# Weights of seven of nine matrices used as float32 in 64-column strips in a graph-attention and mixture-of-experts layer

## The chip, the cores and the metric

One core of a Trainium2 chip runs the whole layer in one launch. The metric is device time in microseconds (us). Engines are TensorE (PE; its weight loads are PEld), VectorE (DVE), ScalarE (ACT), GpSimd (POOL) and SyncE (SP), which issues most DMAs. They meet only at semaphores.

## The reference

The input is x, 96 tokens of 1024 features, with 1536 edges. All is float32.

```python
h = layernorm(x)
q, k, v = h @ wq.T + bq, h @ wk.T + bk, h @ wv.T + bv
q2, k2, v2 = heads(q @ wiq.T + biq), heads(k @ wik.T + bik), heads(v @ wiv.T + biv)   # 16 heads of 64
scores = q2 @ k2.T / 8 + mask          # mask[src, dst] = softplus(weight of the edge's type), -inf without an edge
x = x + (softmax(scores) @ v2) @ wo.T + bo
h = layernorm(x)
gate = softmax(top2(h @ Wr + br))      # 8 experts, the others get weight 0
hid[e] = gelu(h @ W1[e] + b1[e])       # 128 units each
x = x + sum_e gate[e] * (hid[e] @ W2[e] + b2[e])
```

Together W1 of all experts is one 1024 x 1024 matrix, and so is W2; with them there are nine such matrices: Wq, Wk, Wiq, Wik, Wv, Wiv, Wo, W1, W2.

## The kernel before

Each matrix is cut into four chunks of 1 MB (1.05 million bytes), 36 in all, laid out on the host in the order in which they are used (`ORDER`). SyncE loads them one after the other into a ring of eight slots; a slot is free for chunk c + 8 when chunk c has been read for the last time. Activations are kept as "feature tiles": eight tiles of 128 features on the partitions by 96 tokens.

A chunk is used in one of two ways.

A stationary chunk (`stationary_chunk`, L902; chunks 0 and 1 of Wq, all of Wiq and Wik, ten in all) is the weight operand: blocks of 128 x 128 weights are loaded as two strips of 64 columns, each strip filling one half of the array, and the 96 tokens of a feature tile stream through. The result has features on partitions again. Operands are float32, which the compiler turns into two instructions per matmul, so a chunk is 16 blocks x 2 strips x 2 = 64 matmul instructions. The ring slot is read by TensorE itself.

A split chunk (`split_chunk`, L920, and `out_split_chunk`, L946; the other 26) is the moving operand. ScalarE casts it to fp32r as `w_hi` (L406, or two halves at L422 and L425), VectorE subtracts that from the chunk to get `w_lo` (L684, or L689 and L694), into one of five buffers each. The activations are split the same way, and TensorE adds three products per feature tile, tokens as weights: hi x hi, hi x lo, lo x hi, 12 matmuls of 512 columns per chunk. The result has tokens on partitions, so ScalarE brings it out as rows (`natural_out`, L408) and TensorE transposes it back to feature tiles (`natural_transposed`, L994) for Wq's second half, Wk and Wv. For attention the split of the heads' sum is `attention_hi` and `attention_lo`.

After Wo the residual is added as rows of 1024 features per token (`first_residual`, L781) with sums in the same instruction, the mean taken off on VectorE (L827), the rows transposed to feature tiles and split (L831, L539), and the variance summed by ScalarE (L545). The reciprocal deviation is a power on GpSimd (L391). W1's result, again rows, is scaled and given its bias (`hidden`, L863), passes gelu and is weighed by the gate on ScalarE (L465, L471), transposed and split (`hidden_lo`) for W2. TensorE runs small filler matmuls (`keep_warm`) around the second layer norm. VectorE adds x1 to W2's result, and SyncE stores it in three parts.

The edge mask is made on the side: key matmuls (L1023), a count of later edges with the same key (L633), one-hot rows on VectorE and GpSimd (L386, 12 instructions), cell matmuls (L1039).

Every engine runs its own list of work in the order in which it is written in the program; nothing is reordered between items of one engine. So the order around the change is the order of calls in each engine's block: in TensorE's block the chunks 0 to 35 with small work between them, in VectorE's and ScalarE's the splits placed by hand between evacuations, softmax and gates.

## Time and profile before

| | us |
|---|---|
| median of the two runs shown | 133.37 (133.01 and 133.74) |
| the profiled execution | 133.81 |
| its span in the profile | 132.1 |

The span runs from the first to the last instruction in the profile, and 1.71 us of the execution lie around it. Engine time in the profile is of this one execution. Matmuls overlap; the end of a matmul is modelled, so the distance from one start to the next tells more than a duration.

### The profile page before, as it was taken

Reading aid. Unit: us, or ns where it says so; the run is one execution under the profiler, and the core shown is the slowest. Engines: PE = TensorE matmul, PEld = TensorE weight load, DVE = VectorE, ACT = ScalarE, POOL = GpSimd, SP = SyncE. Lnnn points to the kernel's source line nnn. Section 1 sums busy time; section 2 is a strip of 40 time slices with the busy share of each in tenths; the row PEclk is TensorE's granted clock in tenths of the full one; section 3 lists DMA queues with packets and bytes.
Section 4 is the critical chain, followed back from the end, with each engine's and each line's share of the span. In section 5 each row is a group of like instructions: output and inputs, shape, how many; then the busy total and the mean of one; then the engine's idle time right before and its main releaser. Section 6 shows DMA issues by size and latency. Waiting matters only on the chain.

```text
span 132.1 us, 2924 instructions
## 1 busy us (share of the span) xinstructions
PE 124.7 (94%) x1209; PEld 97.9 (74%) x1209; DVE 102.6 (78%) x178; ACT 81.3 (62%) x129; POOL 24.4 (18%) x46
## 2 busy tenths in 40 slices
PE   6999999699999999979989999999999999999992
PEld 2589897477776887966967777676978787668881
DVE  0371999980998398788499779998897998979871
ACT  3043867233993304647995288899892997897700
POOL 7201090699920000000000000000000077000000
PEclk9999999999999999999999999999999999999999
DMA  4999999989999999999999999999999200000012
GB/s 112 412 434 422 407 421 432 429 328 387 429 432 414 373 324 417 419 419 419 377 228 272 318 359 419 422 422 422 422 417 404 99 5 0 0 2 0 0 41 78
DMA packets 6720, 40.08 MB, mean 303 GB/s; under 512 B 1242, under 2 KB 1690, under 8 KB 2100
## 3 DMA queue, kind: packets, MB, share of 16 engines
q1 hardware_dynamic: 6068, 38.48, 73.3%
q10 hardware_dynamic: 640, 1.43, 4.5%
q8 instruction: 9, 0.15, 0.4%
q14 instruction: 3, 0.02, 0.1%
HBM read 39.51 MB, written 0.39 MB: 302 GB/s over the span
## 4 chain that ended last, share of the span: by engine, by line
issue 54%; DMA 11%; POOL 10%; PE 9%; DVE 6%; POOLq 4%; ACT 3%; SPq 2%; DVEq 0%
DMA ring<-weights 11%; POOL hid_all L386 10%; POOLq L70 4%; PE acc L938 2%; PE acc L941 2%; PE acc L940 2%; DVE w_lo L689 2%; SPq L334 1%; DVE w_lo L694 1%; ACT hid_all L471 1%; ACT w_hi L422 1%; PE stat L940 1%; PE stat L938 1%; PE stat L941 1%; ACT hid_all L465 1%
## 5 line engine op out<-in xcount | busy, mean ns | idle before, releaser
L684 DVE TENSOR_TENSOR w_lo<-ring,w_hi 128x2048 fp32r<-128x2048 f32 x14 | 31.8, 2284 | 2.7 <-ACT w_hi L406 2.7
L406 ACT CAST w_hi<-ring 128x2048 fp32r<-128x2048 f32 x14 | 26.3, 1903 | 0.0
L938 PE MATMUL acc<-w_hi,a_hi 128*96 128x512 f32 (+1 forms) x48 | 18.5, 385 | 0.0
L941 PE MATMUL acc<-w_hi,a_lo 128*96 128x512 f32 (+1 forms) x48 | 18.0, 376 | 0.0
L940 PE MATMUL acc<-w_lo,a_hi 128*96 128x512 f32 (+1 forms) x48 | 17.9, 373 | 0.0
L391 POOL TENSOR_TENSOR rstd_n<-rscr_n,mhalf 96x1 f32<-96x1 f32 x1 | 4.8, 4752 | 69.5 <-DVE rscr_n L835 69.5
L938 PE MATMUL stat<-w_hi,g_hi 128*96 128x512 f32 (+1 forms) x32 | 12.1, 379 | 1.5 <-DVE w_lo L689 1.1
L386 POOL TENSOR_SCALAR hid_all<-x_all,ecol_f,code 128x96 bf16<-128x96 f32 x12 | 12.8, 1075 | 4.4 <-DVE code L608 4.4
L422 ACT CAST w_hi<-ring 128x1024 fp32r<-128x1024 f32 x10 | 10.5, 1050 | 4.3 <-DMA ring<-weights 4.3
L689 DVE TENSOR_TENSOR w_lo<-ring,w_hi 128x1024 fp32r<-128x1024 f32 x10 | 12.9, 1292 | 0.3 <-ACT w_hi L422 0.3
L694 DVE TENSOR_TENSOR w_lo<-ring,w_hi 128x1024 fp32r<-128x1024 f32 x10 | 12.2, 1216 | 0.0
L941 PE MATMUL stat<-w_hi,g_lo 128*96 128x512 f32 (+1 forms) x32 | 11.7, 366 | 0.0
L940 PE MATMUL stat<-w_lo,g_hi 128*96 128x512 f32 (+1 forms) x32 | 11.7, 364 | 0.0
L913 PE MATMUL acc<-k,ring 128*64 128x96 f32 x256 | 11.5, 248 | 0.0
L913 PE MATMUL acc<-q,ring 128*64 128x96 f32 x256 | 11.4, 248 | 0.0
L913 PEld LDWEIGHTS acc<-k,ring 128*64 128x64 f32 x256 | 10.8, 137 | 0.9 <-issue 0.8
L913 PEld LDWEIGHTS acc<-q,ring 128*64 128x64 f32 x256 | 10.7, 137 | 1.0 <-issue 0.8
L425 ACT CAST w_hi<-ring 128x1024 fp32r<-128x1024 f32 x10 | 10.5, 1047 | 0.0
L941 PEld LDWEIGHTS acc<-w_hi,a_lo 128*96 128x96 f32 x48 | 7.7, 161 | 2.8
L938 PEld LDWEIGHTS acc<-w_hi,a_hi 128*96 128x96 f32 x48 | 7.8, 162 | 2.3
L940 PEld LDWEIGHTS acc<-w_lo,a_hi 128*96 128x96 f32 x48 | 7.8, 162 | 2.3
L938 PEld LDWEIGHTS stat<-w_hi,g_hi 128*96 128x96 f32 x32 | 5.2, 161 | 4.0 <-DVE w_lo L689 1.7
(189 smaller groups left out, 234.4 us busy)
## 6 DMA issues: line engine op xcount, KB each, us to landing
ring<-weights SPq DMA_DIRECT2D x36, 1024.0 KB, 12.7
x_all<-x ACTq DMA_DIRECT2D x1, 384.0 KB, 7.8
hid_all<-bo ACTq DMA_DIRECT2D x1, 384.0 KB, 12.7
b_all<-b ACTq DMA_DIRECT2D x1, 384.0 KB, 12.1
q<-xT SPq DMA_DIRECT2D x1, 240.0 KB, 3.2
out<-v2n_all SPq DMA_DIRECT2D x1, 192.0 KB, 2.1
out<-v2n_all SPq DMA_DIRECT2D x2, 96.0 KB, 1.7
q<-xT ACTq DMA_DIRECT2D x1, 144.0 KB, 3.4
```

Source lines behind the costliest of these rows:

```text
L70: with ctx:
L386: last = pool.tensor_scalar(dst_hot[:, c], iota_f[:, :], ecol_f[:, 1, c:c + 1], code[:, c:c + 1], ALU.is_equal, ALU.mult)
L406: act.copy(w_hi[:, parts_of(c)], ring[:, c % RING]).then_inc(hi_done, 1)
L422: act.copy(w_hi[:, parts_of(c), 0:PER], ring[:, c % RING, 0:PER]).then_inc(early_hi, 1)
L425: act.copy(w_hi[:, parts_of(c), PER:], ring[:, c % RING, PER:]).then_inc(hi_done, 1)
L684: dve.tensor_tensor(w_lo[:, parts_of(c)], ring[:, c % RING], w_hi[:, parts_of(c)].bitcast(F32), ALU.subtract).then_inc(lo_done, 1)
L689: dve.tensor_tensor(w_lo[:, parts_of(c), 0:PER], ring[:, c % RING, 0:PER], w_hi[:, parts_of(c), 0:PER].bitcast(F32), ALU.subtract).then_in ...
L694: dve.tensor_tensor(w_lo[:, parts_of(c), PER:], ring[:, c % RING, PER:], w_hi[:, parts_of(c), PER:].bitcast(F32), ALU.subtract).then_inc(l ...
L913: last = nc.tensor.matmul(acc_of(c)[j:j + STRIP, N * t:N * (t + 1)], w[:, t, kt, j:j + STRIP], rhs[:, kt], start=(kt == 0), stop=(kt == KT ...
L938: nc.tensor.matmul(out_, hi[:, kt], w_hi[:, parts_of(c), i, first:end], start=(m != W2 and kg == 0 and i == 0), stop=False)
L940: nc.tensor.matmul(out_, hi[:, kt], w_lo[:, parts_of(c), i, first:end], start=False, stop=False)
L941: last = nc.tensor.matmul(out_, lo[:, kt], w_hi[:, parts_of(c), i, first:end], start=False, stop=(kg == 1 and i == KG - 1))
```

## The change

Seven matrices, all but Wiv and W2, are used as stationary float32 chunks in strips; for Wk, Wv, Wo and W1 a chunk holds four feature tiles of input by 512 outputs, and two chunks in a row accumulate into one PSUM bank (`quad_chunk`, `group_chunk`). Only eight chunks are still split, whole (no halves), into four buffers. The order of chunks becomes Wq, Wk, Wv, then Wiq and Wik by pairs, then Wiv, Wo, W1, W2.

- The normalised input `xn` is made once on VectorE for Wk and Wv. Wk's and Wv's results are evacuated with their bias as feature tiles; no rows, no transposes. The transposes go: four for Q, eight each for K, V, x1 and the hidden units.
- x stays in SBUF as feature tiles with bo added early; the loads of x as rows, bo and b1 to 96 partitions go (b1 and bo come as 16 rows of 128 and are transposed once).
- The residual after Wo is added per feature tile. The mean is a sum on TensorE with a constant (`x1_mean`), the variance a square on ScalarE, a reduction on VectorE, a matmul on TensorE, then the power on GpSimd, a diagonal matrix, and two strips on TensorE that spread it over partitions, as in the first layer norm.
- x1 is put into W2's three PSUM regions by eight matmuls with the identity (`x1_to_result`), so VectorE only copies the result at the end.
- Gates are spread over partitions by TensorE: VectorE makes eight diagonal matrices (`gate_diagonals`), `gates_of` multiplies them by ones, VectorE weighs the hidden units (`weigh`).
- The filler matmuls around the second layer norm go. Splits of the remaining chunks stand in one place in ScalarE's list (20 to 23 after the softmax of the first half) and between the softmax or gate steps in VectorE's.

The core of the diff:

```diff
-STATIONARY = ((WQ, 0), (WQ, 1)) + tuple((m, i) for m in (WIQ, WIK) for i in range(4))
+NATURAL = (WIV, W2)
-PARTS = 5
+PARTS = 4
+            def quad_chunk(c, places, rhs, ready=nothing, after_tile=None):
+                landed(pe, c)
+                m, kg, h = chunk_of(c)
+                for t in range(KG):
+                    to, first = places[t]
+                    for i in range(KG):
+                        kt = KG * kg + i
+                        if t == 0:
+                            ready(kt)
+                        last = strips(to, first, ring[:, c % RING, i, P * t:P * (t + 1)], rhs[:, kt],
...
```

ScalarE's list from the scores on:

```diff
             softmax_exp(0)
             softmax_exp(1)
+            for c in range(20, 24):
+                split_hi(c)
             softmax_exp(2)
             v2n_copy(0)
             softmax_exp(3)
```

VectorE's list in the same stretch:

```diff
+            evacuate(12)
             scores(0)
             scores(1)
+            evacuate(13)
             normalise(0)
             normalise(1)
+            evacuate(14)
             split_lo(20)
+            evacuate(15)
             split_lo(21)
             scores(2)
             scores(3)
+            split_lo(22)
             normalise(2)
+            normalise(3)
             split_lo(23)
             attention_sum(0)
             attention_sum(1)
```

VectorE's list from the second variance on:

```diff
+            dve.wait_ge(x1_var_done, 1)
+            dve.tensor_scalar(rscr_n[:, 1:2], stat[0:N, 128:129], EPS, None, ALU.add).then_inc(var_out, 1)
+            split_lo(32)
+            dve.wait_ge(rstd_n_ready, 2)
+            dve.tensor_scalar(rdiag[:, 1], ident[0:N, 0:N], rstd_n[:, 1:2], None, ALU.mult).then_inc(x1_rdiag, 1)
             gate_logits()
             gate_weights()
+            gate_split()
+            gate_diagonals(0)
+            gate_diagonals(1)
+            dve.wait_ge(x1_rstd_done, 1)
+            then(dve.tensor_copy(rstd[:, 1], stat[:, 256:256 + N]))
             hidden(0)
+            split_lo(33)
+            weigh(0)
+            split_lo(34)
+            hidden_lo(0)
             hidden(1)
+            split_lo(35)
+            weigh(1)
+            hidden_lo(1)
```

ScalarE's list in the same stretch:

```diff
+            act.wait_ge(x1_centered, 4)
+            act.activation(x1_sq[:, :, :], x1c[:, :, :], ACT.Square).then_inc(x1_squared, 1)
+            split_hi(32)
             act.wait_ge(logits_ready, 1)
             act.activation(gate[:, :], logit[:, :], ACT.Exp, bias=ntop[:, :]).then_inc(gate_exped, 1)
             act.activation(ntop[:, :], ntop[:, :], ACT.Gelu)
+            split_hi(33)
+            act.wait_ge(gateT_done, 1)
+            act.copy(gateT, acc[2][STACK_ROWS, 0:N]).then_inc(gateT_out, 1)
             gelu(0)
+            split_hi(34)
+            hidden_hi(0)
+            split_hi(35)
             gelu(1)
             hidden_hi(1)
```

TensorE's list from W1 on:

```diff
+            quad_chunk(28, quad_places(w1_bank[0]), x1c, ready_x1)
+            pe.wait_ge(x1_sums, 1)
+            nc.tensor.matmul(stat[0:N, 128:129], part[:, 0], mean_w[:, 0:1], start=True, stop=True)\
...
+            quad_chunk(29, quad_places(w1_bank[0]), x1c, ready_x1)
+            pe.wait_ge(x1_rdiag, 1)
+            strips(stat, 256, ones, rdiag[:, 1], True, True).then_inc(x1_rstd_done, 1)
+            quad_chunk(30, quad_places(w1_bank[1]), x1c)
             pe.wait_ge(parts_ready, 1)
+            nc.tensor.transpose(acc[2][0:STACK_ROWS.stop, 0:N], gate_wide[:, :], ident[0:N, 0:N]).then_inc(gateT_done, 1)
+            gates_of(0)
+            quad_chunk(31, quad_places(w1_bank[1]), x1c)
             pe.wait_ge(gateT_out, 1)
+            gates_of(1)
             pe.wait_ge(b2_split, 1)
...
+            for half in range(2):
+                pe.wait_ge(hid_lo, half + 1)
+                split_chunk(32 + 2 * half, h_hi, h_lo, w2_bank)
+                for quarter in W2_QUARTERS:
+                    split_chunk(33 + 2 * half, h_hi, h_lo, *quarter)
```

The three dots stand for the eight router matmuls and the three b2 matmuls. TensorE's list up to there: 0, variance of x, 1, reciprocal, 2, 3, 4, keys, 5, late biases, 6 to 9, cells, 10 to 16, scores of the first eight heads, 17, 18, 19, 20, scores of the others, 21, transposes of probabilities 0 and 1, 22, heads 0, 23, transposes 2 and 3, 24, heads 1, 25, 26, 27 with mean tiles between its output tiles, the last mean tiles and x1 times identity.

## Rows read from the trace of the kernel before

**Rows 1.** Page: engines' busy time, GB/s in 40 slices, one costly group.
```profile
PE 124.7 (94%) x1209; PEld 97.9 (74%) x1209; DVE 102.6 (78%) x178; ACT 81.3 (62%) x129; POOL 24.4 (18%) x46
...
GB/s 112 412 434 422 407 421 432 429 328 387 429 432 414 373 324 417 419 419 419 377 228 272 318 359 419 422 422 422 422 417 404 99 5 0 0 2 0 0 41 78
...
L386 POOL TENSOR_SCALAR hid_all<-x_all,ecol_f,code 128x96 bf16<-128x96 f32 x12 | 12.8, 1075 | 4.4 <-DVE code L608 4.4
```
**Rows 2.** Timeline of PE: start, length to modelled end, line, [idle before <-releaser].
```profile
25.55 0.47 PE L938 MATMUL stat<-w_hi,g_hi 128*96 128x512 f32 x1 [1.10 <-DVE w_lo L689]
...
58.17 0.92 PE L1052 MATMUL aux<-k,q 64*96 64x96 f32 x16 [0.92 <-DVE xc L717]
...
61.98 2.86 PE L913 MATMUL acc<-q,ring 128*64 128x96 f32 x64
64.67 2.81 PE L913 MATMUL acc<-k,ring 128*64 128x96 f32 x64
...
95.23 0.39 PE L938 MATMUL acc<-w_hi,a_hi 128*96 128x512 f32 x1
...
98.01 0.28 PE L938 MATMUL stat<-w_hi,a_hi 128*96 128x256 f32 x1
```
**Rows 3.** Windows: length, busy us (instructions) per engine, granted clock, DMA share, GB/s.
```profile
15.10:73.65 58.55, 55.63 (x705) 45.15 (x704) 46.98 (x93) 34.63 (x50) 15.86 (x13) 1.00 1.00 382
73.65:88.41 14.76, 14.76 (x103) 10.63 (x101) 13.74 (x21) 10.74 (x25) 0.00 (x0) 1.00 1.01 391
88.41:100.84 12.43, 12.32 (x91) 10.13 (x90) 10.96 (x11) 10.80 (x9) 0.00 (x0) 1.00 1.01 420
100.84:103.58 2.74, 2.63 (x24) 2.03 (x23) 2.36 (x10) 0.94 (x4) 0.00 (x0) 1.00 0.77 323
103.58:117.70 14.12, 14.05 (x75) 9.84 (x72) 12.59 (x25) 12.83 (x27) 4.75 (x1) 1.00 0.01 4
117.70:129.50 11.80, 11.79 (x77) 9.87 (x76) 9.34 (x13) 6.01 (x12) 0.00 (x0) 1.00 0.06 18
129.50:132.10 2.60, 0.00 (x0) 0.00 (x0) 0.42 (x1) 0.00 (x0) 0.00 (x0) 1.00 0.24 68
```
**Rows 4.** Timeline of PE: small work and the first chunk.
```profile
7.16 4.53 PE L913 MATMUL acc<-xc,ring 128*64 128x96 f32 x64
...
31.30 0.82 PE L1023 MATMUL aux<-b_all,key_w 2*128 2x512 bf16 x3
...
47.63 0.74 PE L1039 MATMUL aux<-hid_all,k 128*96 128x96 bf16 x12
...
106.44 1.45 PE L1117 MATMUL aux<-cols_sb,q 128*96 128x8 f32 x16
```
**Rows 5.** Groups by line and shape on DVE and ACT: busy us, mean ns.
```profile
L684 DVE TENSOR_TENSOR w_lo<-ring,w_hi 128x2048 fp32r<-128x2048 f32 x14 | 31.8, 2284 | 2.7 <-ACT w_hi L406 2.7
L406 ACT CAST w_hi<-ring 128x2048 fp32r<-128x2048 f32 x14 | 26.3, 1903 | 0.0
...
L458 ACT ACTIVATE prob<-prob,smax 96x96 f32<-96x96 f32 x16 | 5.8, 365 | 0.9 <-DVE smax L673 0.9
...
L679 DVE TENSOR_TENSOR prob<-prob,sinv 96x384 f32<-96x384 f32 x4 | 2.2, 553 | 0.1
...
L598 DVE TENSOR_REDUCE part<-k 128x96 f32<-128x768 f32 x1 | 1.5, 1489 | 0.9 <-ACT k L398 0.9
...
L553 ACT ACT_TABLE_LOAD x1 | 1.3, 1283 | 0.0
...
L398 ACT ACTIVATE k<-xc 128x768 f32<-128x768 f32 x1 | 0.8, 843 | 5.0 <-DVE xc L594 5.0
```
**Rows 6.** Timelines of POOL and DVE: the two powers, and VectorE beside the second.
```profile
12.30 0.56 POOL L379 TENSOR_TENSOR rstd_n<-rscr_n,mhalf 96x1 f32<-96x1 f32 x1 [7.98 <-DVE rscr_n L614]
...
106.54 4.75 POOL L391 TENSOR_TENSOR rstd_n<-rscr_n,mhalf 96x1 f32<-96x1 f32 x1 [69.52 <-DVE rscr_n L835]
...
106.38 4.48 DVE L684 TENSOR_TENSOR w_lo<-ring,w_hi 128x2048 fp32r<-128x2048 f32 x2
```

More of the change, by code:

```diff
@@ L775, in attention_lo @@
[L775 to L786 removed]
+            build_mask()
@@ L900, in _, with strips, nothing, wait_for_bank @@
         @block.tensor
         def _(pe):
-            def stationary_chunk(c, rhs, ready):
+            def strips(to, first, w, rhs, start, stop):
+                for j in range(0, P, STRIP):
+                    last = nc.tensor.matmul(to[j:j + STRIP, first:first + N], w[:, j:j + STRIP], rhs,
+                                            start=start, stop=stop)
+                return last
+            def nothing(kt):
+                pass
+            def wait_for_bank(g):
+                if g >= ACC:
+                    pe.wait_ge(evac, g - ACC + 1)
@@ L911, in stationary_chunk @@
                             ready(kt)
-                        for j in range(0, P, STRIP):
-                            last = nc.tensor.matmul(acc_of(c)[j:j + STRIP, N * t:N * (t + 1)], w[:, t, kt, j:j + STRIP],
-                                                    rhs[:, kt], start=(kt == 0), stop=(kt == KT - 1))
+                        last = strips(group_bank[GROUPS[g]], N * t, w[:, t, kt], rhs[:, kt], kt == 0, kt == KT - 1)
                 last.then_inc(chunk_done, 1)
-            def nothing(kt):
-                pass
@@ new lines, in quad_places, with group_chunk, split_chunk @@
+            def quad_places(to):
+                return [(to, N * t) for t in range(KG)]
+            def group_chunk(c, rhs, ready=nothing):
+                m, kg, h = chunk_of(c)
+                if kg == 0:
+                    wait_for_bank(GROUPS.index((m, h)))
+                quad_chunk(c, quad_places(group_bank[m, h]), rhs, ready)
+            def split_chunk(c, hi, lo, to, first=0, end=HALF):
+                m, kg, h = chunk_of(c)
+                pe.wait_ge(lo_done, SPLIT.index(c) + 1)
+                out_ = to[0:N, first:end]
@@ L958, in out_split_chunk @@
+                    nc.tensor.matmul(out_, hi[:, kt], w_h, start=(m != W2 and kt == 0), stop=False)
+                    nc.tensor.matmul(out_, hi[:, kt], w_l, start=False, stop=False)
+                    last = nc.tensor.matmul(out_, lo[:, kt], w_h, start=False, stop=(kt == KT - 1))
                 last.then_inc(chunk_done, 1)
-            def keep_warm(n):
-                idle = mean_w[:, :].bitcast(BF16)
-                for i in range(n):
-                    nc.tensor.matmul(late[1][:, 0:2 * P], idle[:, 0:P], idle[:, :], start=True, stop=True)
@@ new lines, in x1_to_result @@
+            def x1_to_result(kt):
+                to = w2_bank if kt < KG else W2_QUARTERS[(kt - KG) // PER][0]
+                first = P * (kt % KG)
+                nc.tensor.matmul(to[0:N, first:first + P], x1[:, kt], ident[:, :], start=(kt in (0, 4, 6)), stop=False)
+            pe.wait_ge(x1_ready, 3)
+            x1_mean(6)
+            x1_to_result(0)
+            x1_to_result(1)
+            pe.wait_ge(x1_ready, 4)
+            x1_mean(7)
+            for kt in range(2, KT):
+                x1_to_result(kt)
```

736 lines of the change are left out of this document (261 added, 475 removed).

## The prediction

> **What bounds the kernel now.** I read the page first [rows 1]: the TensorE row is busy for 94% of the span, but busy time of pipelined matmuls says only that the engine is in use, and VectorE at 78% and ScalarE at 62% are high enough to be what it waits for. The row of GB/s shows the weight stream at some 420 GB/s until about 102 us and nothing behind it. So the last 28 us are bound by the engines alone, and before them the question is whether transfers or TensorE set the pace. One chunk of 1.05 MB takes 2.5 us at 422 GB/s. TensorE takes more: two stationary chunks that follow each other start 2.69 us apart, and a split chunk of twelve matmuls of 512 columns goes from 95.23 to the next at 98.01, 2.78 us [rows 2]. Every chunk costs TensorE more than its transfer, so TensorE in its program order is the bound, together with the few waits of that order.
>
> I then cut the span at the kernel's own stages [rows 3]. Chunks 2 to 19 take 58.55 us, attention with Wiv (chunks 20 to 23) 14.76, Wo (24 to 27) 12.43, the second layer norm 2.74, W1 with router and gates 14.12, W2 11.80, the end 2.60. Eighteen chunks at 2.69 would be 48.4 us, so the first stage holds about 10 us of something else. The timeline says what [rows 2]: TensorE idle for VectorE's `w_lo` and for its value tiles (1.10 and 0.92 us are the longest), changes between 64-column strips and full-width matmuls (a stationary chunk lasts 2.86 us to its modelled end though a like one follows after 2.69, so a change costs up to 0.17; I take 0.1), and transposes of rows back to feature tiles.
>
> **The change, stage by stage.** The important point first: float32 in strips is not dearer per chunk. A split chunk streams 12 matmuls of 512 columns; the same weights held still are 64 strip instructions of 96 columns (each float32 matmul is two instructions). The two cost 2.78 and 2.69 us [rows 2], so 28 chunks in strips gain little on TensorE itself. What goes is the splitting of 28 - 10 = 18 more chunks on ScalarE and VectorE, and the transposes.
>
> Up to chunk 2 nothing that sets the order moves; I start at 15.15 us, as now. (Strips for the mean and the reciprocal of the deviation double few instructions of about 0.04 us each; they lie on the path for 0.1 us at most.)
>
> Chunks 2 to 19: 18 x 2.69 = 48.4, the key matmuls 0.75 and the cell matmuls 0.56 (0.82 and 0.74 in [rows 4], less the drain of the last one, which overlaps what follows), one transpose of the late biases 0.25, the first scores 0.85 (0.92 in [rows 2], less the drain), four changes of mode 0.4: 51.2, ending at 66.4 instead of 73.65. No wait appears: VectorE loses all splits here, so each evacuation follows its chunk within 0.6 us while its bank is needed two chunks (5 us) later; the one-hot rows of GpSimd start earlier and need 12.8 us [rows 1], ending near 33, and are wanted at 38. The stream leads, since it needs 2.5 us a chunk where TensorE needs 2.69. Gain 7.3.
>
> Attention and Wiv: here splitting stays, and it is queued behind the softmax. From the first scores at 58.2: VectorE's scores and maximum of group 0 take 1.2 us (two operations of 384 columns at 0.55 and a small one), two groups of exponentials 2 x 1.45 on ScalarE (four at 0.36) [rows 5], then the four casts of 1.85 each, so `w_hi` of chunk 20 is there at 64.4 and its `w_lo` (2.28) [rows 5] at 66.65: TensorE, free at 66.4, waits 0.35. `w_lo` of 21 is ready at 69.3, in time. VectorE then has the scores of groups 2 and 3 (2.4 us) ahead of `w_lo` of 22, which ends at 75.2 while TensorE is free at 73.95: a wait of 1.35. That of 23 ends at 78.85, just in time. Four chunks 11.1, scores 0.85, sixteen transposes and eight heads 2.1 by the pace of the scores, waits 1.7, changes of mode 0.3: 16.1, to 82.5. Loss 1.3; the casts that the old order hid under chunks 15 to 19 are exposed.
>
> Wo: 4 x 2.69, heads 0.8, six of the eight mean tiles 1.0, mode 0.1: 12.7, to 95.2. Loss 0.3.
>
> Second layer norm: the last two mean tiles 0.34, the eight tiles of x1 times identity. The trace has no such shape: 16 instructions, at the least 128 columns twice through the array, 0.107 each by the pace of the strips, and if weight load and matmul didn't overlap 0.19 (0.08 a load, from 16 router instructions in 1.31 us, 1.45 less the drain [rows 4]). I take 0.115, nearest to the split matmuls that do overlap their loads: 1.84 in all, up to 3.0. They fill the time in which VectorE centres (768 columns, 1.1 by two of its 384-column operations [rows 5]). 2.2 us, to 97.4. Gain 0.5.
>
> W1: 4 x 2.69 = 10.8; variance matmul 0.3; router 1.3 [rows 4]; reciprocal strips, gate transpose, two gate broadcasts (four instructions of 384 columns, 0.65 each by the strips' pace, 1.3 if strips didn't run together) and the b2 matmuls 2.5; mode 0.35. TensorE is ready for W2 at 112.6. It cannot start: the chain beside it is longer. Centred 97.5; square 0.84 and reduction 1.49 [rows 5] to 99.95; variance out at 100.7; then the power on GpSimd. That one is the disputed term. The first power took 0.56 us with VectorE idle, the second 4.75; in the second VectorE ran two subtractions `w_lo` from 106.38 (4.48 us, to 110.86), and the power ended 0.43 after them [rows 6]. So I take it as blocked while VectorE subtracts two SBUF tensors. The new program puts one such subtraction (chunk 32) behind the variance, so 2.28 + 0.43 = 2.7; the ends are 0.56, where that same subtraction still holds VectorE and the gain is 0.45 only, and 4.75, 2.0 later. The Trainium skill ("SBUF — State Buffer", section "Who interferes with whom") says that a VectorE instruction with two SBUF inputs and a GpSimd instruction that reads SBUF exclude each other for a whole instruction; the trace agrees, in that 4.75 us end with the second subtraction. By that rule the value is the 2.7 taken; by the bare duration of the second row it would be 4.75.
>
> From the reciprocal at 103.8: logits, exponential, weights, parts to 106.1; two gate diagonals 1.0, copy 0.25, scaling of hidden half 0 (0.55 [rows 5]) to 107.9. ScalarE, after exponential and table load (1.28 [rows 5]), has the cast of chunk 33 until 108.0; `w_lo` of 33 to 110.3, weighing to 110.8; `w_lo` of 34 waits for its cast (111.4) and ends at 113.7; only then `hidden_lo` of half 0, 114.2. TensorE waits 1.7 us, from 112.6 to 114.3. Loss with it 2.8 (16.9 against 14.12).
>
> W2: 2.79 + 2.83 twice, 11.35 with a change of mode: to 125.65. Half 1 is ready near 118.5 and wanted at 119.9: no second wait, cover 1.4. Gain 0.45 (the old stage held transposes). The end is 2.6 as now; its add becomes a copy of the same tile, at most 0.1 either way.
>
> Sum: the last matmul moves from 129.5 to 125.65, so the span is 132.1 - 3.85 = 128.25. The profiled execution was 133.81, 1.71 around its span: 129.96. The median of the runs shown, 133.37, lies 0.44 lower than that execution, so 129.5; I say 129.6, 2.8% less.
>
> **Rivals.**
> (a) The tail eats the gain. If the power costs 4.75 whatever VectorE does (2.0), and x1 times identity doesn't overlap its loads (1.1), every later step up to W2 shifts: 131.6 to 132.7, within 2%. For it: both terms lie in one serial chain through four engines. Against: [rows 6] ties the power's end to the subtractions.
> (b) Slower: TensorE's clock falls in the wait ahead of W2. The granted clock reads 1.00, the level of 2.4 GHz, in all stretches [rows 3], and no idle in them exceeds 1.1 us [rows 2]; the new wait of 1.7 us is longer and the old kernel's filler matmuls are gone. The first chunk, after the start, lasted 4.53 us [rows 4] where later ones last 2.86 [rows 2]. If W2 ran at that ratio, 1.58, its 11.35 would become 17.9: 136.2. It decides once more than 3.8 of those 6.6 us are lost. Against it: the engine is busy up to the wait.
> (c) The strips don't hold their pace. The trace shows two stationary chunks in a row, never twenty; they are 128 instructions each where a split chunk has 24. If feeding them cost 0.14 us a chunk over 28 chunks, the gain would be gone: 133.5. The Trainium skill ("Runtime: NRT & Kernel Launch", "Instruction fetch mechanics") says that engines fetch instructions in blocks ahead of use and that this is mostly hidden; no run so far shows it for such a length, and by it the sum stands.
> (d) Better: the waits for `w_lo` of 20 and 22 and the one ahead of W2 don't arise, since the softmax or gate steps are shorter than their rows: 3.4 less, 126.2.
>
> **How the numbers follow.** Forecast 129.6 with chance 0.56 (own range 128.2 to 131.3), (a) 0.20, (b) 0.06, (c) 0.08, (d) 0.10. The measurement of this kernel tells about 2% from no change, so faster means below 130.7. The forecast lies below that in nine of ten of its cases: faster 0.50 + 0.10 = 0.60. Same: 0.06 + 0.20 + 0.05 of (c) = 0.31. Slower 0.09. The range 127.2 to 133.5 takes in forecast and (a), half of (c) and a third of (d), with 0.17 left out.
>
> **What would show it.** Right: stationary chunks 2.7 apart from 15 to 66 us without a wait; chunk 20 near 66.5; a wait ahead of chunk 22 for `w_lo`; the second power about 2.7 long and ending just behind a subtraction; the first matmul of chunk 32 near 114 after a wait for `hidden_lo`; 2.8 per chunk after it. Wrong: any gap inside the run of strips, a low granted clock, or chunk 32 starting after 117.

## The result, and the profile after

The changed kernel takes 134.66 us (median of 41 runs, 133.58 to 136.69), the kernel before on the same chips 133.68 (40 runs). The ratio is 1.0064 with a 95% interval of 1.0042 to 1.0087: slower by 0.6%, where 2.8% less was forecast. (The ratios here and below leave out executions more than 1.5% above the fastest of their kernel; the medians take in all.) The profiled execution has a span of 132.8 us against 132.1.

Three rows of the page of the changed kernel answer to [rows 1]: the engines, GB/s in 40 slices, and the instruction queue (packets, MB, share of 16 engines).

```profile
PE 119.7 (90%) x2120; PEld 105.8 (80%) x2120; DVE 63.7 (48%) x145; ACT 38.1 (29%) x74; POOL 16.3 (12%) x46
...
GB/s 139 402 434 411 417 422 412 427 300 382 417 413 417 420 415 422 420 415 425 410 415 383 407 417 341 301 170 148 313 383 296 133 5 0 5 0 0 0 35 83
...
q8 instruction: 16, 0.26, 0.8%
```

VectorE has lost more than a third of its work and ScalarE half, as the change says, and TensorE is still what the time goes through. The instruction queue moved 16 packets of 16 KB; it was 9 in the kernel before, with 2924 instructions against 4633 now.

The windows by stage of the changed kernel, cut as in [rows 3] (window, length, busy time of PE, PEld, DVE, ACT and POOL with counts, granted clock, DMA share, GB/s):

```profile
4.14:12.46 8.32, 7.97 (x152) 7.14 (x154) 3.76 (x8) 0.84 (x1) 0.74 (x2) 1.00 1.01 420
12.46:71.20 58.74, 52.75 (x1189) 50.17 (x1185) 26.80 (x83) 14.04 (x30) 9.99 (x13) 1.00 1.02 407
71.20:87.32 16.12, 14.85 (x97) 10.35 (x97) 11.14 (x15) 7.81 (x23) 0.00 (x0) 1.00 0.94 372
87.32:99.85 12.53, 12.53 (x302) 12.41 (x301) 1.78 (x5) 0.78 (x3) 0.00 (x0) 1.00 0.67 247
99.85:102.25 2.40, 2.40 (x22) 1.99 (x20) 1.36 (x5) 0.11 (x1) 0.00 (x0) 1.00 0.68 246
102.25:118.76 16.51, 15.04 (x291) 13.42 (x290) 13.11 (x24) 11.53 (x14) 2.55 (x1) 1.00 0.11 45
118.76:130.15 11.39, 11.39 (x72) 9.54 (x72) 4.75 (x6) 1.69 (x5) 0.00 (x0) 1.00 0.06 18
130.15:132.80 2.65, 0.07 (x1) 0.00 (x0) 0.42 (x1) 0.00 (x0) 0.00 (x0) 1.00 0.26 73
```

Every stage from chunk 20 on has the length that the prediction gave it, within 0.4 us: 16.1, 12.7, 2.2, 16.9, 11.35 and 2.6 were the terms. The stage of chunks 2 to 19 has not: 58.74 us where 51.2 was worked out, as long as it was in the kernel before (58.55).

What fills it is seen best in TensorE's weight loads (timeline of PEld in the changed kernel: start, length, line, tile, count, and in brackets the idle time before and what ended it; "issue" means that nothing in the profile does):

```profile
22.88 0.13 PEld L721 LDWEIGHTS acc<-xn,ring 128*64 128x64 f32 x1 [0.99 <-issue]
...
26.80 7.78 PEld L721 LDWEIGHTS acc<-xn,ring 128*64 128x64 f32 x186
35.56 3.00 PEld L721 LDWEIGHTS acc<-xn,ring 128*64 128x64 f32 x70 [0.98 <-issue]
...
39.35 1.92 PEld L721 LDWEIGHTS acc<-xn,ring 128*64 128x64 f32 x45
41.96 3.49 PEld L721 LDWEIGHTS acc<-xn,ring 128*64 128x64 f32 x83 [0.69 <-issue]
45.34 1.93 PEld L721 LDWEIGHTS acc<-q,ring 128*64 128x64 f32 x44
47.98 3.50 PEld L721 LDWEIGHTS acc<-q,ring 128*64 128x64 f32 x84 [0.71 <-issue]
51.42 1.87 PEld L721 LDWEIGHTS acc<-k,ring 128*64 128x64 f32 x43
54.38 3.57 PEld L721 LDWEIGHTS acc<-k,ring 128*64 128x64 f32 x85 [1.09 <-issue]
57.82 1.87 PEld L721 LDWEIGHTS acc<-q,ring 128*64 128x64 f32 x42
60.49 1.02 PEld L721 LDWEIGHTS acc<-q,ring 128*64 128x64 f32 x22 [0.80 <-issue]
...
66.56 4.32 PEld L721 LDWEIGHTS acc<-k,ring 128*64 128x64 f32 x103 [0.35 <-issue]
```

Seven pauses, 5.61 us in all. They don't stand where a chunk begins (64 loads): from one to the next are 127 loads (83 + 44, 84 + 43, 85 + 42), each with its matmul. With TensorE's semaphore instructions counted in, the trace has 256 instructions from one such pause to the next, or twice 256 from 22.88 to 35.56: the border between those two blocks, at 29.17, has no pause, as the key matmuls and the gap behind them had stretched the block before it to 6.3 us. 16 KB, 64 bytes for each of 256 instructions, are one packet of the instruction queue. So TensorE stands still where it passes from one block of instructions to the next. Placed in the trace, the packets start at 33.1, 39.3, 45.5, 51.8, 58.0 and 64.2 us: one every 6.2 us. Each of the last five starts 3.5 to 3.8 us after the pause before it ended and lasts 1.0 to 1.1, and the next block runs 2.3 to 2.6 us after the packet's start. Strips use a block up in 127 x 0.042 = 5.35 us. In the kernel before, the packets stand 8 to 17 us apart.

Four TensorE rows of the same timeline are needed below, the first chunk and the three longest of the other waits:

```profile
6.48 2.86 PE L721 MATMUL acc<-xc,ring 128*64 128x96 f32 x64 [0.32 <-DMA ring<-weights]
...
16.61 2.86 PE L721 MATMUL acc<-xc,ring 128*64 128x96 f32 x64 [1.34 <-DVE q L500]
...
79.93 0.47 PE L779 MATMUL acc<-w_hi,v_hi 128*96 128x512 f32 x1 [1.27 <-DVE w_lo L565]
...
118.76 0.48 PE L779 MATMUL aux<-w_hi,h_hi 128*96 128x512 f32 x1 [1.47 <-DVE h_lo L692]
```

### The profile page after: what moved, and what is told of

Its sections match the earlier page's. It is cut to its first block, busy times and chain, and to the rows that moved or that the text cites. A ratio compares the mean times of both kernels' runs of the same rounds, so it can differ in the third digit from the quotient of the medians.

```text
span 132.8 us, 4633 instructions
## 1 busy us (share of the span) xinstructions
PE 119.7 (90%) x2120; PEld 105.8 (80%) x2120; DVE 63.7 (48%) x145; ACT 38.1 (29%) x74; POOL 16.3 (12%) x46
## 4 chain that ended last, share of the span: by engine, by line
issue 61%; DMA 9%; PE 9%; POOL 6%; ACT 5%; DVE 4%; POOLq 2%; SPq 2%; DVEq 0%
DMA cols_sb<-cols 9%; POOL hot L362 6%; PE aux L779 3%; PE aux L781 3%; PE aux L780 3%; ACT w_hi L381 3%; POOLq L61 2%; SPq L306 1%; ACT L447 1%; ACT q L406 1%; DVE q L500 1%; DVE xn L583 1%; DVE q L499 1%; DVE h_lo L692 0%; DVE w_lo L565 0%
## 5 line engine op out<-in xcount | busy, mean ns | idle before, releaser
L721 PE MATMUL acc<-xn,ring 128*64 128x96 f32 x512 | 22.8, 247 | 2.2 <-issue 2.2
L721 PEld LDWEIGHTS acc<-xn,ring 128*64 128x64 f32 x512 | 21.7, 137 | 3.2 <-issue 3.1
L721 PE MATMUL acc<-k,ring 128*64 128x96 f32 x512 | 22.8, 247 | 1.1 <-issue 1.1
L721 PEld LDWEIGHTS acc<-k,ring 128*64 128x64 f32 x512 | 21.7, 137 | 2.0 <-issue 1.8
L565 DVE TENSOR_TENSOR w_lo<-ring,w_hi 128x2048 fp32r<-128x2048 f32 x8 | 18.3, 2285 | 0.7 <-ACT w_hi L381 0.7
L381 ACT CAST w_hi<-ring 128x2048 fp32r<-128x2048 f32 x8 | 14.9, 1892 | 0.0
L721 PE MATMUL acc<-xc,ring 128*64 128x96 f32 x256 | 11.4, 247 | 1.7 <-DVE q L500 1.3
L721 PEld LDWEIGHTS acc<-xc,ring 128*64 128x64 f32 x256 | 10.7, 137 | 2.3 <-issue 1.5
L721 PE MATMUL acc<-v,ring 128*64 128x96 f32 x224 | 10.0, 246 | 0.0
L721 PEld LDWEIGHTS acc<-v,ring 128*64 128x64 f32 x224 | 9.5, 137 | 0.1
```

Of the source, the lines that this page charges most:

```text
L381: act.copy(w_hi[:, parts_of(c)], ring[:, c % RING]).then_inc(hi_done, 1)
L565: dve.tensor_tensor(w_lo[:, parts_of(c)], ring[:, c % RING], w_hi[:, parts_of(c)].bitcast(F32), ALU.subtract).then_inc(lo_done, 1)
L721: last = nc.tensor.matmul(to[j:j + STRIP, first:first + N], w[:, j:j + STRIP], rhs, start=start, stop=stop)
```

## The experiments

My theory S: blocks of instructions come late because the transfer engines are full of weights. Its rivals were that the strips themselves, or their change of block, cost this whatever else goes on.

**e1_stale_chunks.** Chunks 8 to 19 are not transferred; TensorE multiplies what lies in the ring.

```diff
-                sp.dma_start(ring[:, c % RING], weights[c]).then_inc(w_landed[c % RING], 16)
+                if c not in STALE:
+                    sp.dma_start(ring[:, c % RING], weights[c]).then_inc(w_landed[c % RING], 16)
```

> Chunks 8 to 19 are not transferred; TensorE uses what lies in the ring slots, so the result is of other weights. Theory S (TensorE's instructions come in blocks of 16 KB over the DMA engines, and a block arrives late while weights fill these): no pause in the strips while no weights move, some 28 to 46 us; the six pauses between 34 and 66 us shrink to two at most, chunk 20 starts at 67 instead of 71.2, span 128.5 to 129.5. Rival P (long runs of strips pause for a reason inside TensorE): the same pauses after every 128 pairs, span 132 to 133.

131.28 us (one run). Its row of GB/s (a slice is 3.24 us) and weight loads:

```profile
GB/s 124 419 427 427 407 422 415 136 12 5 5 0 5 0 58 410 397 395 359 319 400 410 433 210 273 250 46 326 384 283 271 5 0 5 0 0 0 0 42 80
...
26.93 10.59 PEld L723 LDWEIGHTS acc<-xn,ring 128*64 128x64 f32 x256
...
38.30 5.31 PEld L723 LDWEIGHTS acc<-xn,ring 128*64 128x64 f32 x128
43.56 5.34 PEld L723 LDWEIGHTS acc<-q,ring 128*64 128x64 f32 x128
48.84 5.34 PEld L723 LDWEIGHTS acc<-k,ring 128*64 128x64 f32 x128
```

The same instructions and no pause, and chunk 20 at 66.48 instead of 71.20. That the prediction had 66.4 is chance, as this run, like the changed kernel, starts its chunk 2 earlier; from chunk 4 to chunk 20 it takes 47.1 us, with one pause of 0.99 at 22 us, where weights still moved, and a wait of 0.58 for `w_lo` at the end, and 45.9 were allowed. The strips hold their pace when nothing streams. They also hold it from 48.6 to 66.4 us, where the weights are back at 319 to 410 GB/s: traffic is needed for the pauses, by this run, but engines nearly full are not enough. Of the 4.7 us gained at chunk 20 only 3.4 reach the time; the granted clock fell to 0.59 (114 to 118 us) behind the wait of 1.46 us ahead of W2.

**e4_full_width.** Wk and Wv (chunks 4 to 11) with 128 columns of weights at a time: half the instructions, same stream.

```diff
-                for j in range(0, P, STRIP):
-                    last = nc.tensor.matmul(to[j:j + STRIP, first:first + N], w[:, j:j + STRIP], rhs,
+                for j in range(0, P, wide):
+                    last = nc.tensor.matmul(to[j:j + wide, first:first + N], w[:, j:j + wide], rhs,
```

> Wk and Wv (chunks 4 to 11) as blocks of 128 columns instead of two strips of 64: half the instructions, the same products. Theory S: no pause in chunks 4 to 11, since 256 instructions now last over 10 us. What a chunk costs is open: between 2.7 (if a full block takes as long as its two strips together) and 3.6 us (weight load of 128 columns, 0.11 us, not hidden); span 130.5 to 138. Rival P: pauses at the old times.

139.88 us (one run). A row of weight loads in it:

```profile
27.81 14.37 PEld L721 LDWEIGHTS acc<-xn,ring 128*128 128x128 f32 x128
```

No pause in these four chunks, at 348 GB/s in the first half of them and 420 in the second; but one takes 3.6 us against 2.69 in strips, so this is no remedy.

**e2_two_in_flight and e5_three_in_flight.** SyncE issues a chunk only when the one two (three) before it has landed.

```diff
+                if c >= 2:
+                    sp.wait_ge(w_landed[(c - 2) % RING], 16 * ((c - 2) // RING + 1))
```

> At most two weight chunks are under way at a time instead of up to eight; the same bytes. Theory S with a queue in which the instruction block stands behind all weights that were issued: the block waits 2.5 to 5 us instead of 6, less than the 5.4 us that 256 instructions last, the pauses vanish, span 127 to 129, ratio 0.96 to 0.98 to the kernel before. Theory S with a fixed share of each DMA engine for each queue: depth does not matter, pauses of 0.7 stay, span 132 to 133. Rival P: the same 132 to 133. If two in flight starve the stream itself, waits for weights show at chunk starts and the span rises over 134.

> The changed kernel, but SyncE issues a chunk of weights only when the chunk three before it has landed, so three transfers are under way and not up to eight. Theory S (the pauses of 0.35 to 1.1 us every 256 instructions of TensorE are 16 KB instruction blocks held up while the 16 DMA engines are full of weights, whatever the depth of the queue): three in flight keep the engines near 410 GB/s, the pauses stay at 4 to 6 us in all, and the time is that of the changed kernel within 1%, 134 to 136. Rival D (what holds a block up is the depth of weights queued ahead of it): the pauses shrink with the depth, below 2.5 us in all, without the waits for weights that two in flight had, and the time is 130.5 to 132.5.

Two: 140.09 us, ratio 1.036 (1.027 to 1.044). In the profiled execution, one of 144.27 us, the pauses behind 24 us are gone and TensorE waits for weights instead, so that this run can't choose between the two forms of S. Its waits (total, times, longest):

```profile
PE acc L781 <- DVE w_lo L567: 7.0, 2, 5.8
PE acc L723 <- DMA ring<-weights: 4.6, 4, 1.4
```

Three: 133.98 us, ratio 0.9925 (0.9865 to 0.9984); GB/s as in the changed kernel, six pauses of 4.9 us. As S expected, a queue of three chunks instead of eight changes little as long as the engines stay full.

**e7_paced_four.** Chunk c (up to 23) is issued when TensorE has done chunk c - 4.

```diff
+                if 4 <= c < 24:
+                    sp.wait_ge(chunk_done, c - 4 + 1)
```

> The changed kernel, but chunk c up to 23 is issued only when TensorE has done chunk c minus 4 (the ring of 8 used as one of 4), so the stream follows TensorE's own pace and its engines have idle time whenever TensorE lags. Theory S: instruction blocks find free engines after each chunk, so the pauses fall by half or more, to under 3 us in all; the stream at 2.7 us a chunk is slower than the 2.5 it could run, and if no wait for weights appears the time is 131 to 133. Rival T (the stream is late instead: each transfer of 256 descriptors' worth starts only when a slot is free, and lands after TensorE asks for it): waits for weights of 0.3 us or more at most chunk starts, and 135 to 139.

134.51 us, ratio 1.0008 (0.996 to 1.0056). Its weight loads, and the first line of its waits:

```profile
26.43 10.59 PEld L723 LDWEIGHTS acc<-xn,ring 128*64 128x64 f32 x256
...
43.06 5.34 PEld L723 LDWEIGHTS acc<-q,ring 128*64 128x64 f32 x128
48.34 1.87 PEld L723 LDWEIGHTS acc<-k,ring 128*64 128x64 f32 x43
50.45 3.57 PEld L723 LDWEIGHTS acc<-k,ring 128*64 128x64 f32 x85 [0.24 <-issue]
```

```profile
PE acc L781 <- DVE w_lo L567: 4.7, 4, 2.2
```

With all transfers still made, at 294 to 382 GB/s from 36 to 69 us and not 420, 1.2 us of pauses are left; packets start 5.5 to 5.8 us apart. (A chunk goes as 128 packets of 8 KB in the trace.) But chunk 20 is cast at 64.17, as it lands that late, and TensorE pays 4.7 us for the pieces of chunks 20 to 23. Neither side had that: the pauses went, and the gain went to the next stage.

**e6_early_splits.** The two waits of the order itself, 1.27 and 1.47 us, taken out by order alone:

```diff
+            split_hi(20)
+            split_hi(21)
             softmax_exp(0)
             softmax_exp(1)
...
-            split_lo(34)
             hidden_lo(0)
             hidden(1)
+            split_lo(34)
```

> The changed kernel with an order of its own on ScalarE and VectorE: the roundings of chunks 20 and 21 stand ahead of the first softmax, the subtractions of chunks 20 to 23 one place earlier each, and in the tail hidden_hi(0) and hidden_lo(0) stand ahead of chunk 34's pieces and hidden_lo(1) ahead of chunk 35's. Theory O (the waits of 1.27 us before chunk 22 and 1.47 us before W2 are only the order of these queues): both waits fall below 0.3 us, nothing else appears, and the time is 2.2 to 2.8 below that of the changed kernel, 131.8 to 132.5. Rival (a later wait takes their place, for probabilities before the first attention or for w_lo of chunk 34 or 35): the two waits go, one of 0.8 us or more comes at 80 to 90 or 120 to 126 us, and the gain is under 1.5 us.

131.45 us, ratio 0.9857 (0.9776 to 0.9938). TensorE rows of this kernel at chunk 22 and W2, with no wait ahead of either:

```profile
78.60 0.45 PE L781 MATMUL acc<-w_hi,v_hi 128*96 128x512 f32 x1
...
115.87 0.47 PE L781 MATMUL aux<-w_hi,h_hi 128*96 128x512 f32 x1
```

As theory O had it, both waits are gone and none came in their place. The time fell by 3.2 us, more than its 2.2 to 2.8; W2 starts 2.9 us earlier than in the changed kernel's profile, where the two waits come to 2.74. The pauses are still there (5.9 us), so the two losses are apart.

**e9, e10, e11, e12: both remedies together.** e9 is e6 with the pacing for chunks below 20; e10 also issues the bias columns behind chunk 1, not 3; e11 paces at three; e12 paces only to chunk 17 and lets scores go ahead of the subtraction of chunk 20.

```diff
+                if c == 1:
+                    sp.dma_start(cols_sb[:, :, :], cols).then_inc(cols_landed, 16)
                 if c == 3:
-                    sp.dma_start(cols_sb[:, :, :], cols).then_inc(cols_landed, 16)
                     sp.dma_start(erow[:, :], edge_rows).then_inc(rows_landed, 16)
```

> The changed kernel with both remedies: the orders of ScalarE and VectorE of e6_early_splits, and the pacing of e7_paced_four for chunks below 20 alone (chunks 20 to 35 are issued when their slot is free). Theory S with O (pauses come from full transfer engines, waits from queue order, and the two are independent): pauses of e7 (0.5 to 1.5 us in all instead of 4.7), no wait before chunks 20 to 23 over 0.3, none before W2; 131.45 less 3.5 to 4.2, so 127.2 to 128. Rival (the free issue of chunks 20 to 23 fills the engines while TensorE is in chunks 15 to 19, and its last blocks pause as before, or chunk 20 is late all the same): pauses or waits of 1.5 us or more between 54 and 72 us, and 129 to 130.5.

> e9_early_paced with one transfer moved: the 56 KB of bias and router columns are issued behind chunk 1 and not behind chunk 3. In the changed kernel they land at 15.7, and the first evacuation, and with it a free bank for chunk 4, waits for them (VectorE 2.78 us, TensorE 1.3). Theory: the columns land by 10 to 11 us, both waits vanish, chunk 4 starts by 18.0 and not at 19.3, and the time is 1.0 to 1.4 below e9_early_paced. Rival (the stream is the bound there: chunks 2 to 5 land later by as much, or TensorE waits for them instead): a wait for weights at 12 to 25 us and a gain under 0.4.

> e10_cols_early with the pacing at three chunks and not four. Theory S: engines have more idle time, so the remaining pauses vanish, but a chunk has only two chunk times (5.4 us) from issue to use; where a transfer of 1 MB alone takes some 2 us to start and 2.5 to run it still lands in time, and the time is within 0.5 of e10_cols_early. Rival (each chunk is asked for before it lands): waits for weights of 0.2 us or more at most of chunks 4 to 19, and 2 us or more above e10_cols_early.

> e10_cols_early with the pacing (four chunks) only up to chunk 17, and VectorE's order round chunk 20 changed: scores and the evacuation of chunk 17 first, then the subtraction of chunk 20, the softmax's divisions behind the evacuation of chunk 19. In e9_early_paced and e10_cols_early chunk 20 landed at 64.4, some 5 us later than in e6_early_splits, and VectorE stood 8.7 us in its subtraction with an evacuation behind it, so that TensorE waited 4.1. Theory S with a price (pacing takes the pauses away but costs the stream its lead; chunk 20 must land by 62): chunk 20 lands at 60 to 62, pauses of 1.5 to 3 us in all, no wait over 1 us before chunk 20, chunk 20 starts at 67 to 68.5 and the time is 127.5 to 129.5, below e6_early_splits. Rival (lead and pauses cancel: what the stream is held back, TensorE pays at the split chunks): chunk 20 lands at 63 or later or the pauses are back at 4 us, and the time is 130.5 or more.

All four missed what their theory said: 135.26 us (ratio 1.0037, 0.9991 to 1.0082), 135.02 (1.0064, 1.002 to 1.0107), 136.04 (1.0192, 1.0142 to 1.0242). e12 has a median of 133.98 over 12 runs; its ratio of 0.979 (0.971 to 0.987) rests on the two of them at 130.45 and 131.47, the others are 133.46 to 136.19, so I don't count it as better than e6; its rival (chunk 20 at 63 or later, 130.5 or more) is what came. VectorE, then TensorE, in e9:

```profile
66.30 2.29 DVE L569 TENSOR_TENSOR w_lo<-ring,w_hi 128x2048 fp32r<-128x2048 f32 x1 [8.73 <-ACT w_hi L383]
```

```profile
71.44 0.64 PE L783 MATMUL acc<-w_hi,v_hi 128*96 128x512 f32 x1 [4.07 <-DVE q L506]
```

The root is the same in each: the paced stream has lost its lead, and ScalarE starts on chunk 20 at 64.4 (e9) to 66.4 (e11; e12 65.0) and not at 59.3 as in e6. In e9 to e11 VectorE then stands in the subtraction with an evacuation behind it that TensorE needs (waits of 4.07, 4.23 and 6.51 us); in e12, with its own order, TensorE waits 1.93 and 1.02 us for `w_lo` and 2.53 for the softmax. The early columns did what they should, the wait of 1.22 us ahead of chunk 3 fell to 0.18, and the end did not move, since chunk 20 set it.

**e14_splits_cols.** e6 with the early columns and no pacing.

> e6_early_splits with the bias columns issued behind chunk 1 (as in e10_cols_early) and no pacing. There the early columns took away the first wait (1.22 to 0.18 us) but chunk 20 set the time, late by the pacing. Here chunk 20's pieces are ready at 64.6, 6.7 us ahead of TensorE. Theory: the 0.7 to 1.3 us at chunk 3 come through to the end, 130.2 to 130.8 against 131.45. Rival (the pauses are tied to the stream, and TensorE earlier by 1 us meets the same full engines for longer, with one pause more): 131.3 to 131.8.

130.91 us, ratio 0.9767 (0.9706 to 0.9828), the fastest here and below both kernels. The gain over e6, 0.54 us, is less than the theory's. Its profile shows one reason: with the columns there, TensorE waits 0.89 us for the weights of chunk 3, where e6 waited 1.34 for the evacuation, so only 0.45 is won at that place. Its seven pauses come to 5.6 us by the matmuls (4.7 in e6), one of them 1.62; but the profiled execution took 131.95, the longest of the six, and starts chunk 20 no earlier than e6, so whether the others lost as much there is not shown.

**e8_strip_mean.** The kernel before, with its first mean in strips.

```diff
-                nc.tensor.matmul(stat[:, 0:N], mean_w[:, :], x_sb[:, kt], start=(kt == SUM_TILES), stop=False)
+                for j in range(0, P, STRIP):
+                    nc.tensor.matmul(stat[j:j + STRIP, 0:N], mean_w[:, j:j + STRIP], x_sb[:, kt],
+                                     start=(kt == SUM_TILES), stop=False)
...
```

> The kernel before, with one thing of the change: the mean of the first layer norm (five matmuls with 128 columns of weights) is made in strips of 64 columns. In the kernel before the first chunk of weights takes 4.53 us, in the changed one 2.86. Theory F (those full-width float32 matmuls at 4.3 to 6.1 us leave TensorE at half its pace until 10 us): the first chunk takes 2.9 us, and, if nothing behind it takes the place, the time falls by up to 1.7, to 132 to 133 against 133.7. Rival (the first chunk is slow in the kernel before for another reason, such as what VectorE or the transfers do then, or the gain is lost in a later wait): the first chunk still takes 4 to 4.6, or the time is 133.7 within 0.4.

134.45 us, ratio 1.005 (1.0017 to 1.0083). Its first chunk, and the first line of its waits:

```profile
6.53 2.86 PE L913 MATMUL acc<-xc,ring 128*64 128x96 f32 x64 [0.24 <-DMA ring<-weights]
```

```profile
PE aux L955 <- DVE w_lo L704: 2.6, 3, 1.0
```

The chunk that took 4.53 us [rows 4] takes 2.86, and three waits for `w_lo`, 2.6 us against 0.2 in the kernel before, take the gain: that kernel was bound by its splits there.

**e3, e13, e15, e16, e17: load beside strips outside the first stage.** Transfers that nothing reads, while TensorE is in Wo and W1. In e3 ScalarE issues 28 of 256 KB; in e13 SyncE issues 12 in two slots, with packets of 8 and 4 KB. e15 and e16 have a long run of further strips behind chunk 24, into a bank that nothing reads, with 20 such transfers and with none; e17 has 24, three slots deep.

```diff
+                for _ in range(EXTRA.get(c, 0)):
+                    slot, turn = extras % EXTRA_SLOTS, extras // EXTRA_SLOTS
+                    if turn:
+                        sp.wait_ge(extra_landed[slot], 16 * turn)
...
             quad_chunk(24, wo_low, ao, ready_heads)
             attend(1)
+            for i in range(192):
+                strips(acc[ACC - 1], 0, mean_w, xc[:, i % KT], True, True)
```

> From about 87 us on, 28 additional transfers of 256 KB run into dead buffers, four at a time, while TensorE works on Wo and W1, where the changed kernel has strips but no pauses and the DMA engines are 40 to 80% busy. Theory S: pauses of 0.5 to 1 us appear after every 128 pairs there, two to four of them, Wo takes 13.5 to 14.5 us instead of 12.4, span 134 to 136. Rival P: no pause appears, Wo stays at 12.4, span 132.8 give or take 0.4.

> The changed kernel with 12 more transfers of weights that nothing reads (six of 1 MB in packets of 8 KB into a buffer of their own, six of 0.5 MB in packets of 4 KB), issued by SyncE behind chunks 32 to 35, from 90 us to about 112 us, so that the transfer engines stay near 420 GB/s while TensorE is in the strips of Wo and W1. In the changed kernel these strips show no pause (load 45 to 250 GB/s); in e3_extra_traffic, with packets of 2 KB, they showed none either. Theory S (an instruction block is held up by full engines with large packets): two to four pauses of 0.3 to 1.1 us, marked issue, in 92 to 112 us, and W2 starts 1 to 3 us later. Rival (the pauses belong to the first stage for another reason, or need more than full engines): no pause over 0.2 us while the row of GB/s reads 400 or more, and W2 starts within 0.3 of 118.8 plus whatever chunks 32 to 35 land late.

> e13_large_traffic (here 20 transfers that nothing reads, from 90 us on) with 384 more strips behind chunk 24, of the mean's weights on xc into a bank that nothing reads: 16.1 us of strips at 0.042, so that some 35 us of strips stand in a row where there were 18. Theory S2 (blocks of instructions come in ahead of use and wait in a store of a few; under full engines they come in slower than strips use them, one in some 6.1 us where strips use one in 5.35, so a run of strips pauses only once the store is empty; the split chunks 20 to 23, at a fifth of the instructions per us, fill it): the first 10 to 20 us of strips from 87 us run without a pause, and then pauses of 0.3 to 1.1 us stand every 127 pairs while the row of GB/s reads 360 or more, 1.5 us or more in all by the end of chunk 31. Rival S3 (the pauses of the first stage come from something else that is there alone): no pause over 0.2 us up to the end of chunk 31.

> The changed kernel with the same 384 more strips behind chunk 24 and no further transfers: the control for e15_long_strips_traffic. Theory S2: with the engines mostly idle from 92 us on, blocks come in as fast as they are used, so no pause over 0.2 us stands in the strips from 87 us to W2, and the time is that of the changed kernel plus 16.1: 150.8. Rival S4 (long runs of strips pause by themselves, traffic or not, once a store is empty): pauses as in e15_long_strips_traffic, and 152 or more.

> e16_long_strips (768 more instructions of 0.042 us, so 31.7 us of strips behind chunk 24; its expectation had put them at half of that) with 24 transfers of weights that nothing reads, three under way at a time (2 MB), so that the engines are full from 91 to 123 us; in e15_long_strips_traffic two slots gave 270 to 390 GB/s only. The packets of the instruction queue can be placed in the trace: in the changed kernel one starts every 6.0 to 6.5 us from 20 to 70 us, with the stream at 410 to 420 GB/s, and each pause ends 2.5 to 3.0 us behind the start of its packet; in e16_long_strips they start every 5.0 to 5.5 us, as fast as strips use them (256 instructions in 5.35). Theory S3 (one block at a time, asked for late, and slower by some 0.7 us in full engines): where the row of GB/s reads 400 or more in 91 to 123 us, packets start 6.0 us or more apart and pauses of 0.4 to 1.1 us follow, 1.5 to 4.5 us in all; below 390 none. Rival S4 (only the first stage has them): packets 5.0 to 5.5 apart and no pause.

e3 took 160.51 us, as ScalarE stood in its issues, its square came late, and TensorE waited 21.1 us for that; up to that wait its strips show no pause, from 91 us on at 336 to 424 GB/s. e13 took 136.59 us (1.0214, 1.0134 to 1.0295); at 364 to 416 GB/s (91 to 108 us) its strips show nothing over 0.2 us, and W2 starts at 118.31; what it lost lies in W2, where the granted clock falls to 0.69 (118.31 to 122) and 0.86 (122 to 126). In its plain form S falls: full engines alone do it not. But in Wo and W1 a block lasts longer: from 86.86 to 112.42 us are 541 loads with their matmuls, 4.3 blocks, one in 6.0 us, hardly faster than the packets come in the first stage. So e15 to e17 use blocks up at the strips' pace. (S2 is the theory that grew from this; what e17's text calls S3 is S2 with the packet times put in.) e16 (166.29 us; its expectation had put the added strips at half their time) has none in 31.7 us of strips and packets 5 to 5.5 us apart; e15 (172.88) none either, but its engines moved only 270 to 390 GB/s there. In e17 (176.53) one came, behind a packet that took 2.45 us (weight loads of e17):

```profile
90.22 20.19 PEld L735 LDWEIGHTS acc<-xc,mean_w 128*64 128x64 f32 x486
111.56 11.75 PEld L735 LDWEIGHTS acc<-xc,mean_w 128*64 128x64 f32 x281 [1.15 <-issue]
```

So a pause can arise outside the first stage too, when a block is used in 5.3 us and its successor's packet is slow. But S3 did not hold as it was put: from 98 to 104 us e17's engines moved 404 to 414 GB/s, its packets started 5.4 to 5.5 us apart (96.83, 102.32 and 107.67), and only the last, the slow one, was followed by a pause.

The traces show which part of the fetch the traffic stretches. Counted in blocks of 256 from a pause, the time from TensorE's entry into a block to the start of the packet with the next is at most 0.2 us in e16 at 4 GB/s (100 to 116 us), 2.4 to 2.7 in e17 (94 to 108 us), 2.7 to 3.1 in e1 behind 50 us, 2.9 to 3.2 in e7 (34 to 56 us) and 3.5 to 3.8 in the changed kernel's first stage. From a packet's start to the first use, where TensorE stood waiting for it and the packet itself took about 1 us, it is 2.3 to 2.7. A block of strips lasts some 5.3 us, so by these figures, an estimate, a pause is due once a packet starts more than some 2.8 us after the entry; the runs named here fit that to within some 0.3 us. What remains open is why packets are held longer in the first stage than in e17 at nearly the same GB/s: the rate alone does not say it.

## Why the prediction was wrong, step by step

**The step that failed** is "Chunks 2 to 19: 18 x 2.69 = 48.4 [...] No wait appears." From chunk 4 to chunk 20 it allowed 45.9 us, and 51.9 were taken (19.27 to 71.20); 5.6 of the 6.1 are the pauses. The sum compared chunks by what they cost the array and left out what they cost in instructions: 128 against 24. Rival (c) named the mechanism and was given 0.08. Its price was 0.14 us a chunk over 28 chunks; measured are 5.61 / 16 = 0.35 a chunk over the sixteen under the full stream, and nothing in the eight of Wo and W1. e1 shows that it takes traffic beside the strips, e7 that a thinner stream costs less, e4 that a slower use of instructions is enough to avoid it. The Trainium skill ("Runtime: NRT & Kernel Launch", "Instruction fetch mechanics") has the block of 256 instructions, fetched while the one before it runs, and calls the cost of crossing mostly hidden. The trace agrees with the block and, here, not with the hiding: in the first stage the next one is ready 6.2 us after the last, beside a stream of some 420 GB/s, and strips need it after 5.35. By the rule the sum stood at 129.96; with the measured 5.6 it would have been 135.6.

**A second step failed, the other way:** "Up to chunk 2 nothing that sets the order moves". Chunk 2 starts at 12.46, not 15.15: the first chunk starts 0.7 us earlier and takes 2.86 us instead of 4.53. e8 shows that the strips of the mean do both, and I had put them at 0.1 us of cost. Of those 2.7 us, 1.4 are lost again ahead of chunk 3, whose bank waits for an evacuation that waits for the bias columns to land (VectorE until 15.71). So the misses are +6.1, -2.7 and +1.4, with -0.3 over all the rest: 132.8 instead of 128.25. That the total missed by less than the first stage did is luck.

**Right in mechanism and size:** attention with Wiv at 16.1 (16.12), with a wait ahead of chunk 22 of 1.35 (1.27); the smaller wait of 0.35 ahead of chunk 20 did not arise, as TensorE came 4.8 us later. Wo 12.7 (12.53), the layer norm 2.2 (2.40). The power on GpSimd, taken as 2.7 between ends of 0.56 and 4.75, lasts 2.55 and ends 0.43 us behind the one subtraction beside it, as it did behind the two of [rows 6]; rival (a) falls with that. The rows of GpSimd and VectorE after:

```profile
105.65 2.55 POOL L367 TENSOR_TENSOR rstd_n<-rscr_n,mhalf 96x1 f32<-96x1 f32 x1 [77.57 <-DVE rscr_n L644]
```

```profile
105.49 2.28 DVE L565 TENSOR_TENSOR w_lo<-ring,w_hi 128x2048 fp32r<-128x2048 f32 x1
```

The wait ahead of W2 was 1.7 by the sum and 1.47 in the trace, W2 11.35 (11.39), the end 2.6 (2.65). Rival (b), a lower clock after that wait, did not come in the profiled execution: granted 1.00 from 118.76 on. But in 17 of the 41 executions the mean granted clock reads 0.986 or 0.987, and their median is 135.92 us, where the other 24, at 0.998 or 1.00, have 134.43; no execution of the kernel before that ran beside the experiments reads below 1.00. Where in those 17 the clock fell is not recorded. In e13 it fell in W2, behind a wait of 1.47 us: W2 lasted 13.0 us, 1.6 more, a quarter of the price I had put on it. So (b) came in part, in some executions, and by itself decides nothing: with the clock at 1.00 the time is still 134.43. Of rival (d) only the wait of 0.35 fell away by itself, but e6 shows that its other two were only a matter of order.

## What to carry to other kernels

Count the instructions of the fastest stretch, not of the whole: where an engine uses up a block of 256 in less time than the next needs to come (here 5.35 against 6.2 us beside the first stage's weight stream), the difference is paid at every block, and the profile shows it as short idle times that nothing releases, a fixed number of instructions apart. Slowing the stream removes them but spends the lead on which later stages live, so first take the waits that order alone removes (e6, e14). And a gain at the start of a kernel is only worth what the next shared resource lets through: a bank, a late small transfer, or the stream.

## What was not expected of the hardware

A float32 block of 128 columns of weights takes 3.6 us a chunk where two strips of 64 take 2.69 (e4).

Behind a wait of 4.07 us TensorE ran at the lower clock: in e9 the granted clock reads 0.50 in the second of these windows (columns as above), 1.2 of 2.4 GHz. A wait of 1.47 us ahead of W2 in the changed kernel's profile left it at 1.00, but waits of the same length there were followed by 0.69 in e13 (118.31 to 122 us) and 0.59 in e1 (114 to 118 us). The first eight matmuls behind the wait start 0.43 us apart, and later ones 0.23.

```profile
71.40:72.90 1.50, 1.46 (x4) 1.04 (x5) 0.73 (x2) 1.50 (x10) 0.00 (x0) 0.54 1.00 421
72.90:74.40 1.50, 1.50 (x5) 0.93 (x4) 1.32 (x4) 1.50 (x3) 0.00 (x0) 0.50 0.97 404
```

That is part of why the paced kernels came out slower than their waits alone say.
